# Local attention with 96 key slots for each half of the queries: scores in four quadrants of the array, transpositions by halves of the rows, the maximum subtracted for four heads at once

## The chip, the cores and the metric

The kernel runs on one core of a Trainium2 chip. The metric is the device time of one execution, in microseconds (us). Everything is fp32.

## The reference

Four blocks follow each other, each with its residual: retention attention, a mixture of experts, linear attention with a feed-forward part, and a local transformer of 6 layers. The change touches the last alone. Input is 4 sequences of 1024 positions and 128 features. Its attention layer (`shift_tokens` moves half of the features on by one position):

```python
DIM, DEPTH, HEADS, DIM_HEAD, WINDOW, QK_SCALE = 128, 6, 16, 64, 32, 8.0

def local_attention(q, k, v):        # a query sees its window of 32 keys and the one before
    ...
    mask = (it < jb) | (it > jb + w) | (jb == -1)
    sim = jnp.einsum('bhwie,bhwje->bhwij', bq, bk2) * QK_SCALE
    sim = jnp.where(mask, -jnp.finfo(sim.dtype).max, sim)
    attn = jax.nn.softmax(sim, -1)
    out = jnp.einsum('bhwij,bhwje->bhwie', attn, bv2)

def attn_layer(x, Wqkv, qs, ksc, Wo):
    ...
    q = l2norm(q) * qs
    k = l2norm(k) * ksc
    q = q * cos * scale + rotate_half(q) * sin * scale
    k = k * cos * inv + rotate_half(k) * sin * inv
    return local_attention(q, k, v) ... @ Wo

for i in range(DEPTH):
    x = attn_layer(shift_tokens(x), Wqkv[i], q_scale[i], k_scale[i], Wo[i]) + x
    x = ffn_layer(shift_tokens(x), ln_g[i], ln_b[i], W1[i], b1[i], W2[i], b2[i]) + x
```

## The kernel before

A tile is 128 positions. There are 32 tiles a layer and 192 tile passes in the phase; two tiles (`par` 0 and 1) make one turn of a loop. Each engine has a written-out order of stages for one step, and a stage has a lag: `on(scores, n, p, 3, ...)` works in step n, p on the tile that came in three steps earlier. So one step does one tile's worth of every stage, for tiles of different age. Engines meet at semaphores, and each engine takes its stages strictly in the written order. Eight banks of PSUM serve all this: 0 to 5 are shared by the table `USES` (use, bank, lag), in TensorE's order, and `free_bank` waits until the use before has been emptied.

The way of one tile:

- `turn_x`, `qk` (four matmuls of 512 columns, L2023) and `values` (two, L2029). ScalarE squares q and k (`square`, L1758); VectorE applies the rotation (`rope`, L1882 to L1884), GpSimd adds its two parts (`rope_sum`, L1668). VectorE sums the squares of each head (`sumsq`, L1891), GpSimd takes the power -1/2 (`norms`, L1677).
- Keys are multiplied by their inverse norm (`k_norm`, L1901). Queries aren't: their norm, times 8, is kept as `q_logit_scale` (`rq8`, L1898) and goes onto the scores later. `turn_qk` (L2040) transposes q and k, two heads in each of 16 transpositions of 128x128; ScalarE copies them to `qT` and `kT`.
- `scores` (L2059, L2061, L2063): queries in the rows of the output. The 128 query rows of a head see 128 key slots. For the queries 64 to 127 these are the tile's own keys; for the queries 0 to 63 they are the tile's own first 64 keys and the last 64 of the tile before. Three matmuls a head, on 64x64 of the array.
- `masked` (L1914): VectorE adds the mask and takes the row's maximum, a head at a time. Then `scale_logits` makes (score - maximum) * q_logit_scale, again a head at a time: half of the heads on VectorE (L1931), half on ScalarE (L1801, after VectorE's `neg_max`, L1923).
- `turn_logits` (L2072) transposes 16 heads, ScalarE takes the exponential (`exps`, L1809), `attend` (L2088 with `V`, L2092 with `Vx`, the values of the first window) multiplies with the values, and `dens` (L2103) sums the weights by a matmul with ones.
- The sums go over a DMA into packed form (`pack_dens`), VectorE inverts them (`inv_den`, L1938), two more DMAs spread them over the partitions (`row_dens`, `spread_dens`), GpSimd multiplies (`normalise`, L1696), and `project` (L2114) follows. Then come the residual and the feed-forward part with its layer norm (`ln_stats` L1951, `ln_rstd` L1713, `ln_apply` L1961, `turn_z` L2132, `ffn_up` L2141, `gelu`, `gate` L1968, `ffn_down` L2151, `ffn_out` L1975).

## Time and profile before

| | |
|---|---|
| median of 3 runs | 5231.76 us (5226.85 to 5243.66) |
| the profiled execution | 5248.59 us, its span 5246.7 us |
| TensorE's matmuls busy | 4847.6 us, 92% |
| VectorE busy | 4037.6 us, 77% |
| ScalarE busy | 3751.3 us, 71% |
| GpSimd busy | 3524.7 us, 67% |
| granted TensorE clock, mean | 0.985 |
| the changed phase | from about 1085 us to the end |

PE is TensorE's matmuls and PEld its weight loads, DVE is VectorE, ACT ScalarE, POOL GpSimd; SP is the queue from which the transfers are issued. Matmuls overlap in the records, so what a block of them takes is read from the start of its first to the start of the next block's first. An fp32 matmul appears as two records, a transposition as one. Each row of a group gives the number of instructions, their busy time together and the mean of one.

### The profile page before, as it was taken

To read this page: it belongs to the slowest core of one execution; us is meant where nothing else is said; L and a number is where in the kernel's file an instruction comes from. 1 tells how busy PE (TensorE), PEld (TensorE's weight loads), DVE (VectorE), ACT (ScalarE), POOL (GpSimd) and SP (SyncE) were. 2 spreads that over 40 slices of the span, in tenths; PEclk is the share of its full clock that TensorE was granted. 3 is DMA by queue.
4 is the path that set the end of the run, shared out by engine and by line. 5 is a ranking of instruction groups with operands and counts; after the bars stand their busy time and mean duration, and the time that the engine had idled before them with its cause. 6 is when DMAs were issued, how large, how long until landed. Compare 5 with 4: busy or idle time off the path is not lost.

```text
span 5246.7 us, 166280 instructions
## 1 busy us (share of the span) xinstructions
PE 4847.6 (92%) x53444; PEld 3439.5 (66%) x53444; DVE 4037.6 (77%) x14341; ACT 3751.3 (71%) x8217; POOL 3524.7 (67%) x2665
## 2 busy tenths in 40 slices
PE   8989998869999999999999999999999999999997
PEld 5767775646666666666666666666666666666665
DVE  6822224578888888888888888888888888888885
ACT  2334445448888888888888888888888888888885
POOL 4600002467777887877777787777787777877774
PEclk9989999989999999999999999999999999999998
DMA  1010000021111211112111111111121111211111
GB/s 41 0 33 0 0 0 11 1 62 37 37 37 37 58 40 37 39 37 53 41 39 39 37 51 45 37 37 37 45 53 37 38 37 37 57 39 39 37 37 45
DMA packets 165859, 186.26 MB, mean 36 GB/s; under 512 B 82481, under 2 KB 98105, under 8 KB 164633
## 3 DMA queue, kind: packets, MB, share of 16 engines
q1 hardware_dynamic: 165784, 185.33, 14.0%
q8 instruction: 40, 0.66, 0.1%
q14 instruction: 35, 0.28, 0.0%
HBM read 129.82 MB, written 3.67 MB: 25 GB/s over the span
## 4 chain that ended last, share of the span: by engine, by line
PE 39%; DVE 25%; issue 9%; POOL 4%; DVEq 2%; DMA 0%; POOLq 0%; ACT 0%; SPq 0%; ACTq 0%
DVE logits L1931 8%; DVE logits L1914 7%; PE bank L2141 5%; PE bank L2040 5%; PE bank L2023 4%; PE bank L2103 4%; PE bank L2114 3%; PE bank L2059 3%; PE bank L2088 3%; PE bank L2072 3%; POOL ln_var_eps L1710 2%; PE bank L2029 2%; DVE qk_roped L1882 2%; DVE rope_sin_part L1884 2%; DVE rope_sin_part L1883 1%
## 5 line engine op out<-in xcount | busy, mean ns | idle before, releaser
L1677 POOL TENSOR_TENSOR inv_norm<-sumsq_clamped,neg_half 128x32 f32<-128x32 f32 x192 | 1049.4, 5465 | 23.4 <-POOL sumsq_clamped L1674 15.2
L1668 POOL TENSOR_TENSOR qk_roped<-qk_roped,rope_sin_part 128x1024 f32<-128x1024 f32 x384 | 906.9, 2362 | 8.7 <-DVE rope_sin_part L1884 8.7
L2023 PE MATMUL bank<-wqk,x_shift_T 128*128 128x512 f32 x1536 | 793.9, 619 | 19.1 <-ACT x_shift_T L1741 1.1
L1801 ACT ACTIVATE logits<-logits,neg_max,q_logit_scale 128x128 f32<-128x128 f32 x1536 | 631.2, 484 | 218.9 <-DVE neg_max L1923 218.9
L1931 DVE TENSOR_SCALAR logits<-logits,row_max,q_logit_scale 128x128 f32<-128x128 f32 x1536 | 785.8, 572 | 0.2 <-issue 0.2
L2072 PE MATMUL bank<-identity,logits 128*128 128x128 f32 x3072 | 481.3, 279 | 144.2 <-DVE logits L1931 142.2
L2072 PEld LDWEIGHTS bank<-identity,logits 128*128 128x128 f32 x3072 | 349.9, 141 | 402.9 <-issue 386.2
L1696 POOL TENSOR_TENSOR attn_out_T<-attn_out_T,inv_denoms 128x512 f32<-128x512 f32 x384 | 483.8, 1280 | 188.5 <-DMA inv_denoms<-row_scratch 187.4
L1809 ACT ACTIVATE weights_T<-bank 128x512 f32<-128x512 f32 x768 | 444.8, 595 | 199.1 <-PE bank L2072 196.9
L1710 POOL TENSOR_SCALAR ln_var_eps<-ln_mean_var 128x1 f32<-128x1 f32 x192 | 145.6, 758 | 612.5 <-DVE ln_mean_var L1955 612.1
L1882 DVE TENSOR_TENSOR qk_roped<-bank,rope_tab 128x512 f32<-128x512 f32 x768 | 511.0, 665 | 8.8 <-ACT squares L1758 8.8
L2059 PEld LDWEIGHTS bank<-kT,qT 64*64 64x64 f32 x6144 | 333.5, 133 | 229.4 <-issue 229.4
L2088 PE MATMUL bank<-weights_T,v 128*64 128x96 f32 x6144 | 472.7, 264 | 0.0
L2059 PE MATMUL bank<-kT,qT 64*64 64x128 f32 x6144 | 421.0, 275 | 45.8 <-issue 43.0
L1758 ACT ACTIVATE squares<-bank 128x512 f32<-128x512 f32 x768 | 437.0, 591 | 6.1 <-PE bank L2023 6.1
L1891 DVE TENSOR_REDUCE sumsq<-squares 128x32 f32<-128x2048 f32 x192 | 437.0, 2276 | 0.0
L2088 PEld LDWEIGHTS bank<-weights_T,v 128*64 128x64 f32 x6144 | 309.7, 137 | 176.4 <-issue 176.1
L2029 PE MATMUL bank<-wv,x_shift_T 128*128 128x512 f32 x768 | 414.0, 620 | 4.0 <-DVE rope_sin_part L1884 2.7
L2040 PE MATMUL bank<-identity,qk_roped 128*128 128x128 f32 x3072 | 399.1, 273 | 1.7 <-DVE qk_roped L1901 1.7
L2061 PE MATMUL bank<-kT,qT 64*64 64x64 f32 x6144 | 397.7, 225 | 0.0
L2092 PE MATMUL bank<-weights_T,v_first_window 128*64 128x32 f32 x6144 | 395.7, 208 | 0.0
L1914 DVE CUSTOM_DVE_ANT_0 logits<-bank,mask_now 128x128 f32<-128x128 f32 x1536 | 338.4, 283 | 72.8 <-PE bank L2063 71.2
(248 smaller groups left out, 12109.1 us busy)
## 6 DMA issues: line engine op xcount, KB each, us to landing
inv_denoms<-row_scratch SPq DMA_DIRECT2D x384, 256.0 KB, 3.9
v_first_window<-v SPq DMA_DIRECT2D x383, 128.0 KB, 2.4
wqk<-in_L_ffn_Wqkv SPq DMA_DIRECT2D x6, 1024.0 KB
wv<-in_L_ffn_Wqkv SPq DMA_DIRECT2D x6, 512.0 KB
wo<-in_L_ffn_Wo SPq DMA_DIRECT2D x6, 512.0 KB
denoms_packed<-denoms_rows SPq DMA_DIRECT2D x192, 8.0 KB
row_scratch<-inv_denoms_packed SPq DMA_DIRECT2D x192, 8.0 KB, 1.4
out<-layer_x SPq DMA_DIRECT2D x4, 512.0 KB, 4.4
```

The lines of the kernel that those rows point to most:

```text
L1668: pool.tensor_tensor(t1[:, par, part], t1[:, par, part], t2[:, part], ALU.add).then_inc(u_made, 1)
L1677: pool.tensor_tensor(rn[:, par, :], ssc[:, par, :], neg_half[:, :], ALU.pow).then_inc(rn_made, 1)
L1801: e = act.activation(Sm[:, par, h, :], Sm[:, par, h, :], ACT.Identity, bias=nb[:, par, h:h + 1], scale=rq8[:, par, h:h + 1])
L1882: dve.tensor_tensor(o1, src, tab[:, par, k, :].unsqueeze(1).to_broadcast([P, 8, HD]), ALU.mult)
L1914: e = dve.tensor_tensor_reduce(out=Sm[:, par, h, :], in0=BANK[f"scores{g}"][:, i * P:(i + 1) * P], in1=m, scale=1.0, scalar=-3e38, op0=ALU ...
L1931: e = dve.tensor_scalar(Sm[:, par, h, :], Sm[:, par, h, :], mx[:, par, h:h + 1], rq8[:, par, h:h + 1], ALU.subtract, ALU.mult)
L2023: pe.matmul(BANK[f"qk{j}"][:, :], xsT[:, par, :], wqk[:, j * 512:(j + 1) * 512], start=True, stop=True).then_inc(qk_done, 1)
L2029: pe.matmul(BANK[f"values{j}"][:, :], xsT[:, par, :], wv[:, j * 512:(j + 1) * 512], start=True, stop=True).then_inc(v_done, 1)
L2040: e = pe.transpose(BANK[f"turn_qk{j}"][:, i * P:(i + 1) * P], t1[:, par, col:col + P], ident[:, :])
L2059: pe.matmul(ps[half][HD:P, i * P:(i + 1) * P], qT[rows[half], par, 4 * j + i, HD:P], kT[rows[half], par, 4 * j + i, :], start=True, stop=True)
L2072: e = pe.transpose(BANK[f"turn_logits{g}"][:, i * P:(i + 1) * P], Sm[:, par, 4 * g + i, :], ident[:, :])
L2088: pe.matmul(ps[HD * half:HD * half + HD, i * P + WIN:(i + 1) * P], V[:, par, h * HD:(h + 1) * HD], PT[:, par, 4 * g + i, WIN:P], start=Tru ...
```

## The change

- Keys are kept in one ring: `kT` has 32 + 256 slots, the copy of the last 32 keys of the tile before, then the two tiles of a pair. For each half of the queries the 96 slots are the 32 before the half and the half's own 64. `scores` does a head in two matmuls of 96 columns, one for each half of the queries, so that two heads and two halves fill four quadrants of the array.
- `masked` works on 96 columns. The logits keep 128 columns in memory; the first 32 are set once to -1e30.
- Queries are multiplied by their norm before the transposition, as the keys are (`q_norm`), and the factor 8 goes into the rotation table. `q_logit_scale`, `neg_max` and both `scale_logits` are gone; in their place VectorE subtracts the maximum for four heads in one instruction (`take_max`).
- `turn_qk` and `turn_logits` transpose 64 rows at a time, the two halves of the rows alternating, each to a bank of its own.
- `attend` takes 64 queries a matmul: the first half with `Vx`, which now holds the values in the order of the first half's slots, the second half with `V`. `dens` reads the weights in another stride. `k_prev` scales 32 slots instead of 64 a head.
- The order of every engine is written anew, with the `USES` table, and several lags are one smaller: `qk` 0 for 1, `turn_qk` 1 and 2 for 2, `scores` 2 for 3, `project` 3 for 4, `ffn_down` 5 for 6.

The diff, cut to its core:

```diff
-    kT = sb("kT", [P, 2, H // 2, P])
+    kT = sb("kT", [P, H // 2, WIN + 2 * P])
...
-    PT = sb("weights_T", [P, 2, H, P])
+    PT = sb("weights_T", [P, 2, 4, 8, HD])
...
+    ("turn_logits0", 3, 2),
+    ("turn_logits1", 5, 2),
...
-                pool.tensor_scalar(kT[:, 1, :, HD:P], kT[:, 1, :, HD:P], mask_now[:, P:P + 1], None, ALU.mult).then_inc(kprev_scaled, 1)
+                pool.tensor_scalar(kT[:, :, 0:WIN], kT[:, :, 2 * P:WIN + 2 * P], mask_now[:, SW:SW + 1], None, ALU.mult).then_inc(kprev_scaled, 1)
...
-            def scale_logits(n, par, g):
-
-                T = 2 * n + par
-                act.wait_ge(nb_made, 2 * T + g // 2 + 1)
-                for h in range(4 * g, 4 * g + 4):
-                    e = act.activation(Sm[:, par, h, :], Sm[:, par, h, :], ACT.Identity, bias=nb[:, par, h:h + 1], scale=rq8[:, par, h:h + 1])
-                e.then_inc(logits_act, 1)
...
+            def norm_heads(T, par, j, made):
+                part = t1[:, par, j * INNER:(j + 1) * INNER].rearrange("p (h d) -> p h d", d=HD)
+                dve.wait_ge(u_made, 2 * T + j + 1)
+                dve.tensor_tensor(part, part, rn[:, par, j * H:(j + 1) * H].unsqueeze(2).to_broadcast([P, H, HD]), ALU.mult).then_inc(made, 1)
+
+            def q_norm(n, par):
+                T = 2 * n + par
+                dve.wait_ge(rn_made, T + 1)
+                norm_heads(T, par, 0, qn_made)
...
-                    e = dve.tensor_tensor_reduce(out=Sm[:, par, h, :], in0=BANK[f"scores{g}"][:, i * P:(i + 1) * P], in1=m, scale=1.0, scalar=-3e38,
+                    e = dve.tensor_tensor_reduce(out=Sm[:, par, h, WIN:P], in0=BANK[f"scores{g}"][:, i * SW:(i + 1) * SW], in1=m, scale=1.0, scalar=-3e38,
...
-            def scale_logits(n, par, g):
-
+            def take_max(n, par, g):
                 T = 2 * n + par
                 dve.wait_ge(sm_made, 4 * T + g + 1)
-                dve.wait_ge(rq8_made, T + 1)
-                for h in range(4 * g, 4 * g + 4):
-                    e = dve.tensor_scalar(Sm[:, par, h, :], Sm[:, par, h, :], mx[:, par, h:h + 1], rq8[:, par, h:h + 1], ALU.subtract, ALU.mult)
-                e.then_inc(logits_dve, 1)
+                part = Sm[:, par, 4 * g:4 * g + 4, WIN:P]
+                dve.tensor_tensor(part, part, mx[:, par, 4 * g:4 * g + 4].unsqueeze(2).to_broadcast([P, 4, SW]), ALU.subtract).then_inc(logits_made, 1)
...
+                for i in range(INNER // P):
+                    col = (j // 2) * INNER + i * P
+                    for half in range(2):
+                        rows = slice(HD * half, HD * half + HD)
+                        e = pe.transpose(BANK[f"turn_qk{j + half}"][:, i * HD:(i + 1) * HD], t1[rows, par, col:col + P], ident[rows, rows])
+                e.then_inc(qk_turned, 2)
...
                 for i in range(4):
...
+                    for to in range(2):
+                        for half in range(2):
+                            lo = own - WIN + to * HD
+                            e = pe.matmul(ps[half][HD * to:HD * to + HD, i * SW:(i + 1) * SW], qT[rows[half], par, 4 * j + i, HD * to:HD * to + HD],
+                                          kT[rows[half], 4 * j + i, lo:lo + SW], start=True, stop=True)
...
+                for h in range(8):
+                    for to in range(2):
+                        rows = slice(HD * to, HD * to + HD)
+                        e = pe.transpose(BANK[f"turn_logits{2 * j + to}"][:, h * HD:(h + 1) * HD], Sm[rows, par, 8 * j + h, :], ident[rows, rows])
+                e.then_inc(logits_turned, 2)
...
+                    for to in range(2):
+                        for half in range(2):
+                            h = 8 * j + 2 * i + half
+                            e = pe.matmul(ps[HD * half:HD * half + HD, i * P + HD * to:i * P + HD * to + HD], (Vx, V)[to][:, par, h * HD:(h + 1) * HD],
+                                          PT[:, par, 2 * j + to, 4 * half + i, :], start=True, stop=True)
```

What the new order does, at two places of the loop. First TensorE, from the second block of scores to the sums of the weights. Before, in one step (`bank<-identity,logits` is a transposition of logits, L2114 the projection, L2103 the sums):

```order
L2023 MATMUL bank<-wqk,x_shift_T 128x512
L1490 REGISTER_ALU
L2072 MATMUL bank<-identity,logits 128x128 x4
L1490 REGISTER_ALU
L2023 MATMUL bank<-wqk,x_shift_T 128x512
L1490 REGISTER_ALU
L2072 MATMUL bank<-identity,logits 128x128 x4
L2114 MATMUL bank<-wo,attn_out_T 128x128 x8
L2072 MATMUL bank<-identity,logits 128x128 x4
```

And now, where L2056 is a block of scores, L2071 a transposition of logits, L2110 the projection and L2099 the sums:

```order
L2056 MATMUL bank<-kT,qT 64x96 x16
L2010 ISA
L1489 ISA
L2012 MATMUL bank<-wqk,x_shift_T 128x512
L2063 REGISTER_ALU
L1489 ISA
L2071 MATMUL bank<-identity,logits 128x64 x16
L1489 REGISTER_ALU
L2109 REGISTER_ALU
L2110 MATMUL bank<-wo,attn_out_T 128x128 x8
L2063 REGISTER_ALU
L2071 MATMUL bank<-identity,logits 128x64 x16
```

The transpositions stand in two blocks of 16 halves instead of four of four, with the projection between them. The projection is that of the tile before the one whose logits are turned, as it was.

Second VectorE, from the end of the masking of the second heads on. Before (L1931 is the scaling, L1923 `neg_max`, L1882 the first part of the rotation):

```order
L1914 ISA logits,row_max<-bank,mask 128x128
L1914 ISA row_max 128x1
L1973 REGISTER_ALU
L1975 ISA
L1975 TENSOR_TENSOR layer_x<-bank,x_mid_plus_b 128x128
L1923 SCALAR_TENSOR_TENSOR neg_max<-row_max,q_logit_scale 128x4
L1928 REGISTER_ALU
L1931 TENSOR_SCALAR logits<-logits,row_max,q_logit_scale 128x128 x4
L18 REGISTER_ALU
L1910 REGISTER_ALU
L1914 ISA logits,row_max<-bank,mask 128x128
```

And now, L1920 being the subtraction for four heads, to the end of the last heads (L1963 is `ffn_out`, L1933 the residual):

```order
L1912 ISA logits,row_max<-bank,mask 128x96
L1912 ISA row_max 128x1
L1920 TENSOR_TENSOR logits<-logits,row_max 128x4x96 x2
L1963 ISA
L1963 TENSOR_TENSOR layer_x<-bank,x_mid_plus_b 128x128
L1933 ISA
L1933 TENSOR_TENSOR x_mid<-bank,layer_x 128x128
```

The end of VectorE's step is new as well; L1890 is now there twice, for the queries and for the keys, and the inversion of the sums, L1926, opens the next step behind them:

```order
L1939 BN_STATS ln_stats<-bank 128x6
L1943 BN_AGGR ln_mean_var<-ln_stats 128x2
L1889 REGISTER_ALU
L1890 TENSOR_TENSOR qk_roped<-qk_roped,inv_norm 128x1024
L1889 REGISTER_ALU
L1890 TENSOR_TENSOR qk_roped<-qk_roped,inv_norm 128x1024
L1497 REGISTER_ALU
L1497 COMPARE_AND_BRANCH
L1926 RECIPROCAL inv_denoms_packed<-denoms_packed 128x16
```

So all of the scaling of single heads is out of VectorE's queue, and a second multiplication of 1024 elements a partition is in it.

## Rows read from the trace of the kernel before

**Rows 1.** The page's head: the span, and busy time of each engine.

```profile
span 5246.7 us, 166280 instructions
...
PE 4847.6 (92%) x53444; PEld 3439.5 (66%) x53444; DVE 4037.6 (77%) x14341; ACT 3751.3 (71%) x8217; POOL 3524.7 (67%) x2665
```

**Rows 2.** By stretches: busy us and instructions of each engine, granted clock, DMA share.

```profile
1700.00:2300.00 600.00, 567.92 (x7019) 400.88 (x7017) 517.62 (x1853) 489.03 (x1100) 475.24 (x336) 1.00 0.17 42
```

**Rows 3.** Groups by shape, 2000 to 4000 us: busy us, mean ns, idle before.

```profile
L1801 ACT ACTIVATE logits<-logits,neg_max,q_logit_scale 128x128 f32<-128x128 f32 x748 | 307.4, 484 | 103.8 <-DVE neg_max L1923 103.8
L1891 DVE TENSOR_REDUCE sumsq<-squares 128x32 f32<-128x2048 f32 x94 | 214.0, 2276 | 0.0
L2114 PEld LDWEIGHTS bank<-wo,attn_out_T 128*128 128x128 f32 x1488 | 173.5, 192 | 0.3 <-POOL attn_out_T L1696 0.3
L2072 PEld LDWEIGHTS bank<-identity,logits 128*128 128x128 f32 x1488 | 169.6, 141 | 193.3 <-issue 188.2 <-DVE row_max L1914 0.7
L1923 DVE SCALAR_TENSOR_TENSOR neg_max<-row_max,q_logit_scale 128x4 f32<-128x4 f32 x187 | 45.5, 243 | 0.0
```

**Rows 4.** Waits, 2000 to 4000 us: us in total, times, longest.

```profile
PE bank L2072 <- DVE logits L1931: 67.3, 80, 1.1
```

**Rows 5.** VectorE in order of time: start us, duration us, instruction, count.

```profile
3003.04 0.67 DVE L1882 TENSOR_TENSOR qk_roped<-bank,rope_tab 128x512 f32<-128x512 f32 x1
3003.64 0.41 DVE L1883 TENSOR_TENSOR rope_sin_part<-bank,rope_tab 128x256 f32<-128x256 f32 x1
...
3006.61 1.23 DVE L1901 TENSOR_TENSOR qk_roped<-qk_roped,inv_norm 128x1024 f32<-128x1024 f32 x1
...
3014.99 3.04 DVE L1931 TENSOR_SCALAR logits<-logits,row_max,q_logit_scale 128x128 f32<-128x128 f32 x4
...
3019.63 1.11 DVE L1931 TENSOR_SCALAR logits<-logits,row_max,q_logit_scale 128x128 f32<-128x128 f32 x4
```

**Rows 6.** GpSimd in order of time, the same step.

```profile
3015.40 2.53 POOL L1696 TENSOR_TENSOR attn_out_T<-attn_out_T,inv_denoms 128x512 f32<-128x512 f32 x2 [1.56 <-DMA inv_denoms<-row_scratch]
...
3018.49 5.46 POOL L1677 TENSOR_TENSOR inv_norm<-sumsq_clamped,neg_half 128x32 f32<-128x32 f32 x1 [0.16 <-POOL sumsq_clamped L1674]
```

**Rows 7.** TensorE's matmuls in order of time, the same step and the next.

```profile
3004.43 1.06 PE L2103 MATMUL bank<-weights_T,ones_block 128*32 128x512 f32 x8
...
3006.54 0.39 PE L2088 MATMUL bank<-weights_T,v 128*64 128x96 f32 x4
...
3007.79 1.13 PE L2029 MATMUL bank<-wv,x_shift_T 128*128 128x512 f32 x2
...
3008.94 1.04 PE L2040 MATMUL bank<-identity,qk_roped 128*128 128x128 f32 x8
3009.81 0.27 PE L2015 MATMUL bank<-identity,x_now 128*128 128x128 f32 x1
...
3014.50 0.33 PE L2059 MATMUL bank<-kT,qT 64*64 64x128 f32 x2
...
3015.60 1.98 PE L2023 MATMUL bank<-wqk,x_shift_T 128*128 128x512 f32 x4
...
3020.32 1.95 PE L2114 MATMUL bank<-wo,attn_out_T 128*128 128x128 f32 x16
3022.11 0.60 PE L2072 MATMUL bank<-identity,logits 128*128 128x128 f32 x4
3022.64 0.39 PE L2088 MATMUL bank<-weights_T,v 128*64 128x96 f32 x4
```

**Rows 8.** L491 in the first phase: its loads at 130.65 us, and over all of its runs (ns min/median/max).

```profile
130.65 0.34 PEld L491 LDWEIGHTS bank<-ret_q_by_half,ret_qk_T 32*128 32x128 f32 x8 [0.22 <-issue]
...
L491 PEld LDWEIGHTS bank<-ret_q_by_half,ret_qk_T x256: 181/184/333, 28.3 to 262.7; 32*128 32x128 f32 x128
```

**Rows 9.** SyncE's queue of transfers in order of time.

```profile
3006.28 0.60 SPq L1568 DMA_DIRECT2D denoms_packed<-denoms_rows  x1
...
3010.59 1.30 SPq L1586 DMA_DIRECT2D inv_denoms<-row_scratch  x2
```

More of the change, by code:

```diff
@@ L1716, in step @@
                 on(fetch, n, p, 0)
-                on(rope_sum, n, p, 2, 1)
-                on(normalise, n, p, 4, 0)
-                on(normalise, n, p, 4, 1)
-                on(norms, n, p, 2)
-                on(add_b2, n, p, 4)
                 on(pick_mask, n, p, 1)
-                on(ln_rstd, n, p, 4)
-                on(k_prev, n, p, 2)
                 on(rope_sum, n, p, 1, 0)
+                on(rope_sum, n, p, 1, 1)
+                on(normalise, n, p, 3, 0)
+                on(normalise, n, p, 3, 1)
+                on(k_prev, n, p, 1)
+                on(norms, n, p, 1)
+                on(ln_rstd, n, p, 3)
+                on(add_b2, n, p, 3)
             in_steps(pool, step)
@@ L2102, in dens @@
                 for g in range(4):
-                    e = pe.matmul(BANK["dens"][WIN * g:WIN * g + WIN, :], ones[:, :], PT[:, par, 4 * g:4 * g + 4, :].rearrange("p a b -> p (a b)"),
+                    e = pe.matmul(BANK["dens"][WIN * g:WIN * g + WIN, :], ones[:, :], PT[:, par, g // 2 * 2:g // 2 * 2 + 2, g % 2 * 4:g % 2 * 4 + 4, :].rearrange("p t i q -> p i t q"),
                                   start=True, stop=True)
```

260 lines of the change are left out of this document (115 added, 145 removed).

## The prediction

> **What bounds the kernel now.** I read the page first: of the span of 5246.7 us TensorE's matmuls fill 4847.6, VectorE 4037.6, ScalarE 3751.3, GpSimd 3524.7 [rows 1]. Then the table by stretches, in the part that the change touches. In 600 us of its steady state TensorE is busy for 567.9 us, VectorE for 517.6, ScalarE for 489.0, GpSimd for 475.2, at the full granted clock, so neither the clock nor the DMA (0.17 busy) is at issue [rows 2]. The length of one tile comes from a group that runs once a tile: `sumsq` ran 94 times in the 2000 us from 2000 to 4000, so a tile takes 21.3 us [rows 3]. 600 us are then 28.2 tiles, and a tile costs TensorE 20.1 us, VectorE 18.4, ScalarE 17.3, GpSimd 16.9, and leaves TensorE 1.2 us idle. With 192 tiles in the phase, 1 us a tile is 192 us.
>
> Two of the waits name what else matters. TensorE waits for VectorE's scaled logits 80 times, 67.3 us in all, 0.7 us a tile [rows 4]. The reason stands in VectorE's timeline: four scalings of one group of heads took 3.04 us at 3014.99 but 1.11 us at 3019.63, the same four instructions [rows 5]. At 3015.40 GpSimd ran its two `normalise` multiplications (2.53 us, two SBUF inputs); the fast four fell into its power, begun at 3018.49 [rows 6]. So VectorE's scaling from SBUF to SBUF stands still while GpSimd multiplies, and not while it takes the power: some 1.9 us a tile lost on the path from scores to transposed logits.
>
> **The change on TensorE.** Each step in us a tile:
> - Scores. A block of 48 matmul instructions (fp32 runs each matmul as two) took 1.10 us from 3014.50 to 3015.60 [rows 7]. The new block has 32, and each quadrant streams 4 x 96 instead of 4 x 128 columns, twice. By the count it would be 0.73 us, by columns 0.83. I take 0.78: -0.32 a block, **-0.64** a tile. Bounds: 0 and -0.74.
> - Transpositions. Two blocks of four took 0.87 us from 3008.94 to 3009.81, 0.109 each [rows 7]. Now 16 halves do this work, 64 columns each, in pairs on separate halves of the rows. No row has a transposition by half. The nearest is L491 in the first phase: eight weight loads of 128 columns, on 32 rows each, took 0.34 us together, where one of them alone lasts 0.18 [rows 8]. Row groups do load side by side. If a pair then costs its 64 columns, that is 0.055, and eight pairs cost 0.44. I take 0.48: four times -0.39, **-1.57** a tile. Bounds: -1.74, and +3.5 if all 64 halves go one behind another at 0.109.
> - Attention times values. 1.25 us from 3006.54 to 3007.79 [rows 7]. The instruction count stays at 32, the columns of each half too, but 96 and 32 become 64 and 64. A 32-column matmul is too short to cover a load of 64 columns; a 64-column one is about as long. I take 1.10: **-0.3** for two blocks, bounds 0 and -0.6. The denominators keep their four matmuls of 512 columns (1.06 us at 3004.43 [rows 7]); I cost the new stride at nothing, and a cost there would lie open.
> - Change between whole and split array. In the order this happens 10 times a tile before and 17 times after. Four logits transpositions followed by a split block take 0.53 us from 3022.11 to 3022.64 instead of 4 x 0.109 [rows 7], so 0.08 a change: **+0.55**.
>
> Sum: 20.1 - 0.64 - 1.57 - 0.3 + 0.55 = **18.1 us** of TensorE. The Trainium skill speaks against the middle of this list: "TensorEngine Tiling (Array Packing)", Key Properties, says that changing the tiling mode drains the engine. It gives no price, and the row above is what I charge.
>
> **VectorE.** The scaling goes (3.04 + 1.11), and so do `neg_max` and `q_logit_scale` (0.5). Masking drops 32 of 128 columns in 16 instructions; by the step from 256 elements (0.41) to 512 (0.67) an element costs 1.0 ns [rows 5], so -0.5. Added are four subtractions of 384 elements, 0.54 each by the same step, 0.5 from start to start, +2.0, and `q_norm`, like `k_norm` 1.23 at 3006.61 [rows 5], +1.2. 18.4 - 4.15 - 0.5 - 0.5 + 2.0 + 1.2 = 16.4. All five added ones read two SBUF tensors, so what holds the scaling up may hold them up: a subtraction that meets `normalise` loses up to 1.3 us. In the new order that delay falls ahead of `residual`, where VectorE waits for the projection anyway. If that cover is gone, it lengthens VectorE to 17.7, still under TensorE.
>
> **ScalarE** loses 8 scalings of 0.484 [rows 3]: 17.3 - 3.9 = 13.4. **GpSimd** keeps its list, the one smaller part is `k_prev`, so 16.9.
>
> **The loop through the denominators.** These are now normalised and projected one step earlier. From the end of the sums at 3005.49 [rows 7] the chain runs through the packing DMA at 3006.28, the spreading DMA at 3010.59 [rows 9], and `normalise`, which ends at 3017.93 [rows 6]: 12.4 us. Then come, in the new order, the projection (1.79 us, 3020.32 to 3022.11 [rows 7]), half the logits transpositions 0.5, a q/k matmul and a values matmul of about 0.96 each, and the next sums 1.06: 5.3. The loop needs 17.7 us a tile. It fits under 18.9, with 1.2 to spare.
>
> **From the sum to the time.** TensorE 18.1 plus idle time. Before it was 1.2, of which 0.7 was the wait for the scaled logits; that pair is gone, but all queues are now within two microseconds of each other. I take 0.8: **18.9 us a tile**, 2.4 less, 461 us over 192 tiles. The pipeline reaches back five tiles instead of six; filling and draining it is one partial step shorter, which I put at half a tile, about 10 us. The profiled execution took 5248.6 us, so 4778; the median of the runs lies 17 us (0.3%) under it, so **4765 us**.
>
> **The rivals.**
> - *The load is the bound of a transposition by halves* (chance 0.15). Both halves load 128 columns, as the whole one did. If that takes 0.109, a pair costs what one cost before, and the 1.57 is not there: 19.7 + 0.5 = 20.2 us a tile, -211 - 10, so 5010. For it: a plain load of 128 columns lasts 192 ns. Against it: the load ahead of a transposition lasts only 141 ns [rows 3], 50 ns less, so it should itself be near 0.06. The Trainium skill, "TensorE: Matmul & The Clock Gate", LDWEIGHTS (loading the stationary operand), has the load go by columns alone, P/1.2 ns, which is this rival's case; the row with 141 beside 192 speaks against one price for both kinds.
> - *A new wait takes TensorE's place* (0.15). The subtractions and both norms, 4.4 us a tile of two-input work, meet GpSimd's two-input work, `rope_sum` and `normalise`; or the denominators' loop is stretched by a late `inv_den`, which stands behind `k_norm` in VectorE's queue. With 2.3 us more in the loop a tile is 20.0 us: -250 - 10, so 4975. For it: the 3.04 us above. Against it: nothing on that path is now longer than 17.7.
> - *Slower: the halves do not overlap* (0.05). In the turns of q, k and the logits all 64 run one behind another. 20.1 - 0.64 - 0.3 + 0.55 + 3.5 + 0.5 = 23.7 us, +461, 5690. It decides from 0.145 us a pair on. L491 speaks against it [rows 8].
> - *The change gives nothing that counts* (0.03): TensorE's saving is eaten by idle time, 21.3 us remain.
> - The forecast itself: 0.62, with its own range of 18.2 to 19.5 us a tile, 4625 to 4880.
>
> **How the numbers follow.** The range takes in the forecast, the load-bound case and the new wait: 4600 (TensorE at all its lower bounds, 17.6, with 0.4 idle would be 4590) to 5020. Outside lie the last two rivals and some of the tails. A measurement here tells 0.3%, 16 us, from no change. Faster: 0.62 + 0.15 + 0.15, 0.92; same 0.02; slower 0.06.
>
> **What would show it.** Right: `sumsq` repeats every 18.9 us; a turn block of 16 halves lasts about 0.48 us and a scores block 0.78; TensorE is over 0.93 busy; no wait of TensorE for VectorE over 0.5 us a tile; subtractions of 0.5 us, some near 1.3 where they meet `normalise`. Wrong: a turn block of 0.87 (the load is the bound) or 1.7 us (no overlap); TensorE under 0.9 busy with a wait on `inv_denoms`, `ln_out` or `q_norm` in front; subtractions of over 1.5 us on average.

## Result and the profile after

The changed kernel took 5003.16 us (median of 4 runs, 4997.25 to 5016.95) against 5233.77 us before. The ratio is 0.956 with an interval of 0.9535 to 0.9588. That is 231 us less where I had forecast 467 less: the direction was right, and half of the gain is missing.

The head of the page after, answering to [rows 1]:

```profile
span 4997.2 us, 163485 instructions
...
PE 4547.9 (91%) x53444; PEld 3079.1 (62%) x53444; DVE 4018.9 (80%) x13189; ACT 3199.4 (64%) x6681; POOL 3701.4 (74%) x2666
```

TensorE has 300 us less to do and VectorE only 19 us less. The table by stretches, answering to [rows 2], with the whole steady part as a second row:

```profile
1700.00:2300.00 600.00, 558.31 (x7497) 371.40 (x7495) 548.55 (x1793) 434.77 (x930) 535.59 (x361) 0.99 0.21 51
1700.00:4100.00 2400.00, 2229.93 (x29891) 1482.78 (x29891) 2195.72 (x7182) 1736.34 (x3710) 2138.53 (x1435) 0.99 0.21 51
```

The groups by shape from 2000 to 4000 us, for the subtraction and GpSimd's scaling, and the scaling before, where its mean was 1280 ns:

```profile
L1696 POOL TENSOR_TENSOR attn_out_T<-attn_out_T,inv_denoms 128x512 f32<-128x512 f32 x188 | 236.9, 1280 | 85.6 <-DMA inv_denoms<-row_scratch 85.1
...
L1920 DVE TENSOR_TENSOR logits<-logits,row_max 128x384 f32<-128x384 f32 x400 | 371.6, 967 | 0.0
L1697 POOL TENSOR_TENSOR attn_out_T<-attn_out_T,inv_denoms 128x512 f32<-128x512 f32 x200 | 286.5, 1454 | 50.6 <-DMA inv_denoms<-row_scratch 49.3
```

A tile has four subtractions, so 400 of them in 2000 us make a tile 20.0 us long; the forecast was 18.9 and before it was 21.3. The 2400 us hold 120 tiles, which gives TensorE 18.6 us a tile and 1.4 us idle (forecast 18.1 and 0.8), VectorE 18.3 (16.4), ScalarE 14.5 (13.4), GpSimd 17.8 (16.9). So the missing 1.1 us a tile is 0.5 more work on TensorE and 0.6 more waiting. The waits over the same 2000 us, answering to [rows 4], say for whom:

```profile
PE bank L2071 <- DVE logits L1920: 108.9, 83, 1.8
DVE x_mid L1933 <- PE bank L2110: 88.0, 100, 4.5
```

TensorE's wait for VectorE's logits has not gone with the scalings. It has grown from 67.3 to 108.9 us, from 0.7 to 1.1 us a tile. One step in order of time shows how, VectorE and GpSimd first (start us, duration us), answering to [rows 5, 6]:

```profile
3208.55 1.49 DVE L1920 TENSOR_TENSOR logits<-logits,row_max 128x384 f32<-128x384 f32 x1
...
3209.97 1.61 DVE L1920 TENSOR_TENSOR logits<-logits,row_max 128x384 f32<-128x384 f32 x1
...
3212.93 0.55 DVE L1920 TENSOR_TENSOR logits<-logits,row_max 128x384 f32<-128x384 f32 x1
```

```profile
3208.36 1.27 POOL L1697 TENSOR_TENSOR attn_out_T<-attn_out_T,inv_denoms 128x512 f32<-128x512 f32 x1 [0.37 <-DMA inv_denoms<-row_scratch]
...
3209.59 1.58 POOL L1697 TENSOR_TENSOR attn_out_T<-attn_out_T,inv_denoms 128x512 f32<-128x512 f32 x1
...
3211.83 5.46 POOL L1678 TENSOR_TENSOR inv_norm<-sumsq_clamped,neg_half 128x32 f32<-128x32 f32 x1
```

In this step the two engines take turns, a whole instruction each. GpSimd's first scaling ends at 3209.63, and the first subtraction, begun at 3208.55, ends 0.41 us after that. The second scaling then waits 0.3 us for it and lasts 1.58, to 3211.17; the second subtraction ends 0.41 us after that, at 3211.58. The two took 3.03 us together; the third and the fourth take 1.01. These run in 0.55 each beside GpSimd's power, which does not hold them up. This step is a bad one, but not a rare one: over 98 tiles of the 2000 us the first subtraction lasts 1.17 us on average and the second 1.51, the third and fourth 0.59. In some tiles the scaling starts so late, after its DMA, that the first two run free. And TensorE, answering to [rows 7]:

```profile
3203.11 0.27 PE L2128 MATMUL bank<-identity,ln_out 128*128 128x128 f32 x1
3203.32 0.71 PE L2034 MATMUL bank<-identity,qk_roped 64*128 64x64 f32 x16
3203.96 0.33 PE L2004 MATMUL bank<-identity,x_now 128*128 128x128 f32 x1
...
3206.78 0.34 PE L2088 MATMUL bank<-weights_T,v_first_half 128*64 128x64 f32 x4
...
3207.86 0.94 PE L2147 MATMUL bank<-w,hidden_T 128*128 128x128 f32 x6
3208.73 0.89 PE L2056 MATMUL bank<-kT,qT 64*64 64x96 f32 x32
3209.55 1.13 PE L2012 MATMUL bank<-wqk,x_shift_T 128*128 128x512 f32 x2
3212.03 0.71 PE L2071 MATMUL bank<-identity,logits 64*128 64x64 f32 x16 [1.36 <-DVE logits L1920]
3212.68 2.05 PE L2110 MATMUL bank<-wo,attn_out_T 128*128 128x128 f32 x16
3214.88 0.71 PE L2071 MATMUL bank<-identity,logits 64*128 64x64 f32 x16 [0.16 <-ACT weights_T L1803]
```

The first block of logits transpositions waits 1.36 us for the second subtraction. The projection stands behind that block in TensorE's queue, and `residual` (L1933) behind the projection. Taking starts one from the next, a scores block lasts 0.82 us (3208.73 to 3209.55), a block of 16 halves 0.64 (3203.32 to 3203.96) and a block of attention times values 1.08 (3206.78 to 3207.86).

### The profile page after: what moved, and what is told of

It is laid out like the page before. It is cut to its first block, busy times and chain, and to the rows that moved or that the text cites. A ratio compares the mean times of both kernels' runs of the same rounds, so it can differ in the third digit from the quotient of the medians.

```text
span 4997.2 us, 163485 instructions
## 1 busy us (share of the span) xinstructions
PE 4547.9 (91%) x53444; PEld 3079.1 (62%) x53444; DVE 4018.9 (80%) x13189; ACT 3199.4 (64%) x6681; POOL 3701.4 (74%) x2666
## 3 DMA queue, kind: packets, MB, share of 16 engines
q1 hardware_dynamic: 171928, 210.41, 17.1%
## 4 chain that ended last, share of the span: by engine, by line
PE 55%; issue 9%; DVE 6%; POOL 4%; ACT 2%; DMA 1%; ACTq 0%; DVEq 0%; POOLq 0%; SPq 0%
PE bank L2012 11%; PE bank L2088 7%; PE bank L2018 7%; PE bank L2056 6%; PE bank L2071 5%; PE bank L2137 5%; DVE logits L1920 5%; PE bank L2034 4%; PE bank L2099 4%; PE bank L2147 3%; ACT weights_T L1803 2%; POOL inv_norm L1678 1%; POOL qk_roped L1668 1%; PE bank L2123 1%; PE bank L2004 1%
## 5 line engine op out<-in xcount | busy, mean ns | idle before, releaser
L1668 POOL TENSOR_TENSOR qk_roped<-qk_roped,rope_sin_part 128x1024 f32<-128x1024 f32 x384 | 904.4, 2378 | 17.1 <-DVE rope_sin_part L1878 17.1
L1920 DVE TENSOR_TENSOR logits<-logits,row_max 128x384 f32<-128x384 f32 x768 | 709.1, 962 | 0.0
L2071 PE MATMUL bank<-identity,logits 64*128 64x64 f32 x6144 | 277.2, 229 | 241.0 <-DVE logits L1920 209.4
L1790 ACT ACTIVATE attn_out_T<-bank 128x512 f32<-128x512 f32 x384 | 229.3, 597 | 415.4 <-PE bank L2088 415.4
L2071 PEld LDWEIGHTS bank<-identity,logits 64*128 64x128 f32 x6144 | 233.8, 140 | 423.2 <-issue 421.8
L1890 DVE TENSOR_TENSOR qk_roped<-qk_roped,inv_norm 128x1024 f32<-128x1024 f32 x384 | 455.9, 1228 | 25.2 <-POOL inv_norm L1678 23.4
L2110 PE MATMUL bank<-wo,attn_out_T 128*128 128x128 f32 x3072 | 411.4, 288 | 20.1 <-POOL attn_out_T L1697 19.7
L2088 PE MATMUL bank<-weights_T,v_first_half 128*64 128x64 f32 x6144 | 398.1, 228 | 0.0
L2110 PEld LDWEIGHTS bank<-wo,attn_out_T 128*128 128x128 f32 x3072 | 371.8, 197 | 36.3 <-POOL attn_out_T L1697 16.8
L2088 PE MATMUL bank<-weights_T,v 128*64 128x64 f32 x6144 | 379.4, 222 | 0.0
L2056 PE MATMUL bank<-kT,qT 64*64 64x96 f32 x12288 | 343.2, 249 | 2.0 <-ACT kT L1784 1.1
```

The source lines that it names most:

```text
L1668: pool.tensor_tensor(t1[:, par, part], t1[:, par, part], t2[:, part], ALU.add).then_inc(u_made, 1)
L1920: dve.tensor_tensor(part, part, mx[:, par, 4 * g:4 * g + 4].unsqueeze(2).to_broadcast([P, 4, SW]), ALU.subtract).then_inc(logits_made, 1)
L2056: e = pe.matmul(ps[half][HD * to:HD * to + HD, i * SW:(i + 1) * SW], qT[rows[half], par, 4 * j + i, HD * to:HD * to + HD], kT[rows[half], ...
L2071: e = pe.transpose(BANK[f"turn_logits{2 * j + to}"][:, h * HD:(h + 1) * HD], Sm[rows, par, 8 * j + h, :], ident[rows, rows])
L2088: e = pe.matmul(ps[HD * half:HD * half + HD, i * P + HD * to:i * P + HD * to + HD], (Vx, V)[to][:, par, h * HD:(h + 1) * HD], PT[:, par, 2 ...
L2110: e = pe.matmul(BANK["project"][:, 0:DIM], OT[:, par, k, :], wo[:, k, :], start=(k == 0), stop=(k == INNER // P - 1))
```

## Experiments

The rate of each kernel below is counted as above, from how often a subtraction or `sumsq` ran in the same 2000 us. Theory L: the subtractions and the scaling hold each other up, and the transposition waits for it. The rival P: TensorE's own work, above all the halves, is what is missing. The rival D: the loop of the denominators with its transfers sets the pace. The ratios measured are all to the kernel before, to which the changed kernel stands at 0.956; those expected for `masks_first`, `no_subtract`, `no_normalise` and `whole_turns` are to the changed kernel, and the text below gives these four in that form too.

**Cut either side of the meeting short.** `no_subtract` subtracts from one column of each head only, `no_normalise` scales one column only; both leave that much of the computation out.

```diff
-                part = Sm[:, par, 4 * g:4 * g + 4, WIN:P]
+                part = Sm[:, par, 4 * g:4 * g + 4, WIN:WIN + 1]
```

```diff
-                part = OT[:, par, 4 * j:4 * j + 4, :].rearrange("p a b -> p (a b)")
-                pool.tensor_tensor(part, part, rden[:, par, j, :], ALU.mult).then_inc(ot_made, 1)
+                part = OT[:, par, 4 * j:4 * j + 4, :].rearrange("p a b -> p (a b)")[:, 0:1]
+                pool.tensor_tensor(part, part, rden[:, par, j, 0:1], ALU.mult).then_inc(ot_made, 1)
```

> The changed kernel with the subtraction cut to one column of each head; 95 of 96 logits keep their maximum, so its output is not the reference's. It takes some 3.4 us of VectorE's time out of each tile, the held-up part with it, and leaves TensorE's work whole. Theory L: TensorE then sets the pace at the sum of its blocks, 18.0 to 18.4 us a tile: 4680 us, ratio 0.935. Theory P: TensorE sets the pace already, ratio over 0.985. Theory D: the denominators' loop was 17.7 us by its parts before; if it has grown to 20.0 nothing changes, ratio over 0.985.

> The changed kernel with GpSimd's normalisation cut to one column, so its output is not the reference's. GpSimd's two multiplications of 1.45 us are gone, and with them what the subtractions meet, 2.7 us of the denominators' loop too. Theory L: all subtractions last 0.55 to 0.6 us, a tile takes about 19.0 us: 4810 us, ratio 0.96. Theory D: the loop is 2.7 us shorter, ratio 0.93 or under. Theory P: ratio over 0.99.

Measured: 0.9115 (0.9099 to 0.913) and 0.9087 (0.9072 to 0.9102), both 18.8 us a tile; of the changed kernel's time that is 0.953 and 0.950. L had given 0.935 and 0.96. The first missed, TensorE's own work being 18.5 us and not 18.0 to 18.4; the second lies between L and D, which had 0.93 or under. P and D had over 0.985 for the first and are out by it: the scaling and the transfers are whole there, and a tile takes 18.8 us all the same. With the scaling gone the full-sized subtractions take 0.56 us, and TensorE is busy for 98.5% of the steady part. The groups and the stretch of `no_normalise`:

```profile
L1920 DVE TENSOR_TENSOR logits<-logits,row_max 128x384 f32<-128x384 f32 x426 | 220.9, 560 | 0.0
```

```profile
1700.00:4100.00 2400.00, 2364.66 (x32008) 1572.72 (x32010) 2153.22 (x7684) 1857.04 (x3972) 2013.61 (x1537) 1.00 0.23 54
```

So the meeting costs 1.2 us a tile, and without its cost TensorE sets the pace at 18.5 us of work and 0.3 idle. Shortening one side alone could be read as VectorE or GpSimd having less to do. That both give the same 18.8, one with GpSimd's full load and one with VectorE's, speaks for the meeting. `no_subtract` does not end the meeting, it only bounds what it costs. VectorE's subtractions of one column, two at 2204.27 and two at 2241.40, and the scalings that begin at 2204.00:

```profile
2204.27 1.09 DVE L1920 TENSOR_TENSOR logits<-logits,row_max 128x4 f32<-128x4 f32 x2
...
2241.40 0.28 DVE L1920 TENSOR_TENSOR logits<-logits,row_max 128x4 f32<-128x4 f32 x2
```

```profile
2204.00 2.50 POOL L1697 TENSOR_TENSOR attn_out_T<-attn_out_T,inv_denoms 128x512 f32<-128x512 f32 x2 [0.30 <-DMA inv_denoms<-row_scratch]
```

Two instructions of four elements a partition take 0.28 us, and 1.09 when the first comes 0.27 us into a scaling. How long the held-up instruction is by itself does not matter; it waits for the other's end.

**The masks first.** VectorE masks all four groups and subtracts then, which should move the subtractions past the scaling.

```diff
-                on(take_max, n, p, 2, 0)
-                on(take_max, n, p, 2, 1)
                 on(masked, n, p, 2, 2)
                 on(masked, n, p, 2, 3)
+                on(take_max, n, p, 2, 0)
+                on(take_max, n, p, 2, 1)
```

> The changed kernel with one thing moved: VectorE masks all four groups of heads first and then subtracts the four maxima; before that it subtracts after every second group. Theory L (the subtractions stand still while GpSimd normalises, and the transposition of the logits, with the projection behind it, waits): in the changed kernel the first two subtractions, which begin just as GpSimd starts to normalise, last 1.17 and 1.47 us on average instead of 0.55; now the masking of the last two groups (1.4 us, not held up) falls into that time, the mean subtraction drops from 0.96 to about 0.65 us, TensorE's wait for them from 1.1 to under 0.5 us a tile, and a tile takes 19.3 instead of 20.0 us: 4870 us, ratio 0.973. Theory P (TensorE's own work fills the tile) and theory D (the loop of the denominators with its transfers sets it): no change, ratio 0.995 to 1.005.

Measured: 1.0162 (1.0143 to 1.0182), slower than the kernel before, and 1.063 of the changed kernel, 21.5 us a tile. No theory had that: L gave 0.973, P and D about 1. The subtractions do fall to 612 ns on average, but TensorE waits longer for them, because the first of them now stands behind the masks of scores that TensorE makes late. VectorE's and then TensorE's timeline, one step:

```profile
3237.74 2.05 DVE L1920 TENSOR_TENSOR logits<-logits,row_max 128x384 f32<-128x384 f32 x4
```

```profile
3239.30 0.71 PE L2071 MATMUL bank<-identity,logits 64*128 64x64 f32 x16 [2.12 <-DVE logits L1920]
3239.95 3.01 PE L2110 MATMUL bank<-wo,attn_out_T 128*128 128x128 f32 x16
```

The wait is 2.12 us. The projection behind it takes 3.01 us instead of 2.05, at a granted clock of 0.65. Over the 2000 us the mean granted clock is 0.96 where the changed kernel has 0.99. Of the 1.5 us a tile that this order costs, TensorE's busy time takes 0.7 (1788.7 us for 93 tiles, against 1855.3 for 100) and its idle time 0.8. So part of the loss is the clock, and only the rest is the later end of the subtractions. What starts the transposition is when the second subtraction ends, not how long it takes.

**Whole transpositions again**, with and without the scaling. `whole_turns` turns 128 rows at once, four per bank, in the changed kernel; `free_whole_turns` does so in `no_normalise`.

```diff
-                    for half in range(2):
-                        rows = slice(HD * half, HD * half + HD)
-                        e = pe.transpose(BANK[f"turn_qk{j + half}"][:, i * HD:(i + 1) * HD], t1[rows, par, col:col + P], ident[rows, rows])
+                    e = pe.transpose(BANK[f"turn_qk{j + i // 4}"][:, i % 4 * P:(i % 4 + 1) * P], t1[:, par, col:col + P], ident[:, :])
```

> The changed kernel with q, k and the logits transposed with all 128 rows at once again, 4 transpositions to a bank; scores, subtraction and order stay. A turn of eight is 0.87 us instead of 0.64, four turns a tile: TensorE has 0.9 us more work. Theory P: a tile takes 0.9 us more, 5176 us, ratio 1.035. Theory L: TensorE had 1.9 us of idle and stalls a tile, and only the two turns of logits lie in the path that goes back and forth with VectorE: 0.3 to 0.5 us more, 5060 to 5100 us, ratio 1.012 to 1.02. Theory D: no change to 1.01.

> The changed kernel with the scaling cut to one column, and the transpositions as 128 rows at once as in the kernel before (the scores in quadrants and the four-head subtraction stay). With the scaling there, whole transpositions cost 0.4 us a tile. Theory L says that TensorE sets the pace at 18.7 us once the scaling is gone; then 6 blocks at 0.87 instead of 12 half blocks at 0.64 between them for the same 32 transpositions weigh in full, 0.6 to 1.0 us a tile: 19.3 to 19.7 us, ratio 0.930 to 0.950 (against 0.9087 with halves). Rival M (TensorE is not the bound even then): 0.0 to 0.3 us a tile, ratio 0.909 to 0.923.

Measured: 0.9715 (0.9699 to 0.9731), 1.016 of the changed kernel and 0.4 us a tile more, as L said; and 0.9252 (0.9232 to 0.9273), 19.2 us, 0.45 more than `no_normalise`. The second missed: the value lies between the two expectations. The blocks themselves last as long as expected, and a single transposition shows where some of their gain may go. TensorE in `whole_turns`:

```profile
3211.47 1.04 PE L2033 MATMUL bank<-identity,qk_roped 128*128 128x128 f32 x8
3212.35 1.02 PE L2019 MATMUL bank<-wv,x_shift_T 128*128 128x512 f32 x2
3213.21 0.27 PE L2125 MATMUL bank<-identity,ln_out 128*128 128x128 f32 x1
3213.32 1.04 PE L2033 MATMUL bank<-identity,qk_roped 128*128 128x128 f32 x8
```

A block of eight whole ones lasts 0.88 us here, so the four blocks of halves save 4 x 0.24, some 0.95. But L2125 ahead of a whole block takes 0.11 us until the next start, while the same step ahead of a block of halves took 0.2 (L2128 from 3203.11 to 3203.32). I read this as the cost of a change between whole and split array, about 0.1, and the halves bring more such changes. Of 0.95 some 0.45 arrives; that the changes make up the whole of the other 0.5 is not shown.

**The kernel before without its scaling.** The same cut in the kernel before (its line 1696).

> The kernel before with the scaling of attention's output on GpSimd cut to one column of four heads (so the output leaves that scaling out). It tells how much of the change's worth the scaling took. Theory L: the kernel before had such a loss too but a smaller one, since its four-head VectorE instruction was the masking alone; its period falls from 21.3 to 20.1 to 20.6 us, ratio 0.95 to 0.97, so that without the scaling on either side the change is worth 1.4 to 1.9 us a tile. Rival N (the scaling disturbs only the changed kernel): period 21.2 or more, ratio 0.99 to 1.0, and the whole forecast 2.4 us was in the change.

Measured: 0.9612 (0.9591 to 0.9633), 20.2 us a tile. Its scalings of single heads on VectorE (L1931) met GpSimd's scaling too, at 1.1 us a tile. Their rows from 2000 to 4000 us, in the kernel before and in this run:

```profile
L1931 DVE TENSOR_SCALAR logits<-logits,row_max,q_logit_scale 128x128 f32<-128x128 f32 x748 | 384.2, 574 | 0.0
...
L1931 DVE TENSOR_SCALAR logits<-logits,row_max,q_logit_scale 128x128 f32<-128x128 f32 x792 | 220.4, 343 | 0.0
```

The expectation had the masking in that place; it is the scalings that shrink. So without scaling on either side the change is worth 20.2 - 18.8, 1.4 us; with it, 21.3 - 20.0, 1.3. The change neither removed nor much worsened the old meeting. The prediction had written of it "that pair is gone".

**Subtract from the accumulation bank, a head at a time.** The operand is then the score in the bank and the mask in SBUF. `psum_subtract` does it for all four groups, `hybrid_subtract` for the first two. (The kernel before did not do this, as the first expectation has it: its scalings read the masked scores in SBUF.)

```diff
-        EMPTIED[f"scores{j}"] = [(sm_made, 4, j + 1)]
+        EMPTIED[f"scores{j}"] = [(logits_made if j < 2 else sm_made, 4, j + 1)]
...
+                if g < 2:
+                    m = mask_now[:, 0:SW] if par == 0 else mask[:, 4, 0:SW]
+                    for i in range(4):
+                        h = 4 * g + i
+                        e = dve.scalar_tensor_tensor(Sm[:, par, h, WIN:P], BANK[f"scores{g}"][:, i * SW:(i + 1) * SW], mx[:, par, h:h + 1], m, ALU.subtract, ALU.add)
+                    e.then_inc(logits_made, 1)
+                    return
```

> The subtraction no longer reads and writes the same on-chip block for four heads: sixteen instructions of one head each (scores in the accumulation bank minus the head's maximum, plus the mask) take the place of the four of L1920, as the kernel before did it. Theory L (the four-head subtraction on VectorE and the scaling on GpSimd stretch each other when they meet, and the scores' transposition waits for it): each small subtraction takes 0.17 to 0.30 us whether the scaling runs or not, the scaling comes back from 1.45 to about 1.3 us, and the tile period falls from 20.0 to 19.0 to 19.3 us: ratio 0.920 to 0.935. Rival M (the wait is one of plain VectorE work, of which sixteen small instructions have no less, 16 x 0.2 = 3.2 us against 3.9): no faster than the changed kernel by more than 0.2 us a tile, ratio 0.948 to 0.957.

> The per-head subtraction from the accumulation bank for the first two groups of heads alone, which meet the scaling; the four-head one stays for the last two, which do not meet it and take 0.6 us each. Theory L: the first two groups cost about 0.8 us each instead of 1.2 and 1.5, the last two 0.55 each, so 2.7 us a tile instead of 3.9, and the period falls to 18.9 to 19.1 us, TensorE's own: ratio 0.913 to 0.925. Rival M: as psum_subtract, 0.948 to 0.957. If this beats psum_subtract by less than 0.3%, what VectorE does in sum no longer matters and TensorE sets the pace.

Measured: 0.9667 (0.9648 to 0.9686), 20.4 us, and 0.9254 (0.9236 to 0.9271), 19.2 us. The second is at the edge of what L gave, the first missed both expectations. In both, the scaling is back at 1.27 us and eight small subtractions take 1.9 us whether it runs or not: this form does not meet it. VectorE and GpSimd in `hybrid_subtract`:

```profile
3207.24 1.90 DVE L1923 SCALAR_TENSOR_TENSOR logits<-bank,row_max,mask 128x96 f32<-128x96 f32 x8
```

```profile
3207.32 2.50 POOL L1697 TENSOR_TENSOR attn_out_T<-attn_out_T,inv_denoms 128x512 f32<-128x512 f32 x2 [0.34 <-DMA inv_denoms<-row_scratch]
```

`psum_subtract` missed by a side effect that I had not costed. The banks of the scores are now held until the subtraction, and the projection uses the bank of `scores2`. TensorE in `psum_subtract`, and its wait over 2000 us, which the profile puts half to the subtraction and half to nothing that it shows:

```profile
3213.04 0.71 PE L2074 MATMUL bank<-identity,logits 64*128 64x64 f32 x16
3215.10 2.02 PE L2113 MATMUL bank<-wo,attn_out_T 128*128 128x128 f32 x16 [1.35 <-issue]
```

```profile
PE bank L2113 <- issue: 62.2, 46, 1.4
PE bank L2113 <- DVE logits L1922: 61.9, 48, 1.4
```

The wait in front of the transposition is gone and another of 1.35 us stands in front of the projection, 1.3 us a tile by the two rows.

**The same instructions, one group at a time.** If only the meeting counts, it is enough to move one subtraction ahead of it.

```diff
                 on(masked, n, p, 2, 0)
-                on(masked, n, p, 2, 1)
                 on(take_max, n, p, 2, 0)
+                on(masked, n, p, 2, 1)
                 on(take_max, n, p, 2, 1)
```

`hybrid_one_by_one` is this order in `hybrid_subtract`; `hybrid_second_only` is this order with the subtraction from the bank for the second group alone.

> The changed kernel with VectorE's order mask 0, subtraction 0, mask 1, subtraction 1 in place of mask 0, mask 1, subtractions 0 and 1; the instructions are the same. In the changed kernel both of these subtractions begin after GpSimd's scaling has begun and take 3.03 us together. Theory L (each subtraction pays only while the scaling runs): the first one now runs 0.7 us earlier, mostly ahead of the scaling, and takes about 0.6 us; the second still meets it, 1.2 to 1.6. The pair's end comes 0.8 to 1.1 us earlier and the period falls from 20.0 to 19.0 to 19.5 us, ratio 0.918 to 0.938. Rival Q (what counts is the number of subtractions ahead of the transposition, not when they run): sum and period as in the changed kernel, 0.953 to 0.959.

> The version with the per-head subtraction from the accumulation bank for the first two groups (ratio 0.9254), in the order mask 0, subtraction 0, mask 1, subtraction 1. There TensorE waited 0.32 us a tile for bank 1, which the first group's subtraction holds until 0.95 us after the second group's masking. Theory B (that wait is on the path): the bank comes free 0.7 us earlier, the wait goes, and the period falls from 19.1 to 18.75 to 18.95 us, ratio 0.909 to 0.919. Rival C (TensorE's stay is taken up by the next wait, since the subtractions' end does not move): 19.1 us, ratio 0.923 to 0.928.

> The same order, with the per-head subtraction for the second group of heads alone, the only one that then meets the scaling; the first is a four-head subtraction, ahead of the scaling. If it runs free (0.55 us in place of four of 0.225), VectorE has 0.35 us less and the transposition of the logits is ready 0.35 us earlier, and bank 1 is free after the masking. Theory L and B: period 18.7 to 18.9 us, ratio 0.907 to 0.918, at least as good as hybrid_one_by_one. Rival C: 0.923 to 0.928. If the first subtraction still meets the scaling's start (above 0.9 us on average), it lies 0.3 to 0.6 us a tile above hybrid_one_by_one.

Measured: `one_by_one` 0.9242 (0.9215 to 0.9268), 19.1 us a tile, with not one instruction changed. VectorE, GpSimd (whose rotation sums and scalings these are) and TensorE in it:

```profile
3210.80 0.74 DVE L1920 TENSOR_TENSOR logits<-logits,row_max 128x384 f32<-128x384 f32 x1
...
3212.29 0.81 DVE L1920 TENSOR_TENSOR logits<-logits,row_max 128x384 f32<-128x384 f32 x1
```

```profile
3206.43 4.70 POOL L1668 TENSOR_TENSOR qk_roped<-qk_roped,rope_sin_part 128x1024 f32<-128x1024 f32 x2
...
3211.32 1.36 POOL L1697 TENSOR_TENSOR attn_out_T<-attn_out_T,inv_denoms 128x512 f32<-128x512 f32 x1 [0.19 <-DMA inv_denoms<-row_scratch]
```

```profile
3213.45 0.71 PE L2071 MATMUL bank<-identity,logits 64*128 64x64 f32 x16 [0.27 <-issue]
```

The first subtraction begins before the scaling. It lasts 0.74 and not 0.55 because it meets the end of the rotation sum: that ends at 3211.13, and the subtraction 0.41 us later. The second comes late in the first scaling, which ends at 3212.68, and is done 0.42 us after that, at 3213.10. It pays only the rest of the instruction that it runs into: 0.74 + 0.81 in place of 1.49 + 1.61. On average over the tiles the two take 0.65 and 1.05 us in place of 1.17 and 1.51. My expectation of 1.2 to 1.6 for the second was too high for that reason. TensorE's wait of 1.36 us is 0.27, and over the 2000 us its waits for the subtractions are 17.1 us in place of 108.9.

`hybrid_one_by_one` got worse, 0.9345 (0.9318 to 0.9373), outside both expectations. The wait for bank 1 is gone, but TensorE now waits 0.71 us in the step shown by its trace for the second group's last subtraction:

```profile
3203.50 0.71 PE L2078 MATMUL bank<-identity,logits 64*128 64x64 f32 x16 [0.71 <-DVE logits L1923]
```

There was little to win: the 0.32 us for bank 1 stood in every second tile only (15.8 us in 2000, 52 times). And the order has a price. VectorE in `hybrid_one_by_one`:

```profile
3199.59 0.25 DVE L1912 CUSTOM_DVE_ANT_0 logits<-bank,mask 128x96 f32<-128x96 f32 x1
...
3200.29 0.08 DVE L1912 DVE_READ_ACCUMULATOR2_ANT row_max<- 128x1 f32 x1
3200.41 0.99 DVE L1923 SCALAR_TENSOR_TENSOR logits<-bank,row_max,mask 128x96 f32<-128x96 f32 x4
...
3202.15 0.99 DVE L1923 SCALAR_TENSOR_TENSOR logits<-bank,row_max,mask 128x96 f32<-128x96 f32 x4
```

Each lot of four begins 0.12 us after the read of the group's last maximum. In `hybrid_subtract` the eight follow the masks without that gap. From the start of the first mask to the end of the last subtraction it is 3.55 us here (3199.59 to 3203.14) and 3.31 there (3205.83 to 3209.14). That is 0.24 us more, and by the ratios the tile is 0.25 us longer. This stretch orders all the runs that change nothing but the form and the place of the subtractions, `psum_subtract` with its held banks aside. Each value is a mean over the tiles from 2000 to 4000 us, and the last three ratios lie within each other's intervals:

| run | first mask to end of second subtraction, us | ratio |
|---|---|---|
| `masks_first` | 5.08 | 1.0162 |
| the changed kernel | 4.02 | 0.9562 |
| `hybrid_one_by_one` | 3.55 | 0.9345 |
| `hybrid_subtract` | 3.31 | 0.9254 |
| `one_by_one` | 3.27 | 0.9242 |
| `hybrid_second_only` | 3.21 | 0.9225 |

`hybrid_second_only` gives 0.9225 (0.9197 to 0.9253), no different from `one_by_one` within the intervals; its expectation of under 0.918 missed. It, `one_by_one` and `hybrid_subtract` all beat the changed kernel by 3.2 to 3.5%, and the simplest of them is the one that swaps two lines.

## Why the prediction was half right

**TensorE's 18.1 us** was 18.6, or 18.5 undisturbed. *Scores* -0.64: measured 1.10 to 0.82 a block, -0.56. *Attention times values* -0.3: 1.25 to 1.08, -0.34. *Transpositions* -1.57: the mis-sized term. A block of 16 halves lasts 0.64 us, not 0.48, which makes -0.92, and 0.65 us of the expected gain is not there. I had priced a pair at 0.06, from its 64 columns; it takes 0.08. The halves do overlap, so neither the 1.7 us rival nor the 0.87 of the load-bound rival came; the truth lies between my value and the second. *Changes of array mode* +0.55: what is left of the sum, 18.6 - 20.1 + 0.56 + 0.92 + 0.34, is +0.3. That part of them is already inside the measured blocks is likely but not shown.

**VectorE's 16.4 us, and the step that failed.** The prediction saw that a subtraction which meets `normalise` loses up to 1.3 us, and then wrote: "In the new order that delay falls ahead of `residual`, where VectorE waits for the projection anyway." That cover does not exist. The projection stands behind the logits transposition in TensorE's queue, and that transposition waits for the delayed subtractions; a delay of VectorE delays the projection too, and `residual` with it. I had followed what waits on VectorE but not what stands between on TensorE. Also, both of the first two subtractions meet the scaling, not one. In the step shown that costs VectorE 3.03 - 1.01, 2.0 us; on average it is 4 x (0.967 - 0.560), 1.6 us a tile, and 1.2 of it reach the period, by `no_normalise`. The four subtractions take 3.9 us where 2.0 were forecast, and that is VectorE's whole miss, 18.3 for 16.4.

**The idle 0.8 us** rested on "that pair is gone": the pair was gone, its successor stood in the same place, again read and wrote SBUF, and TensorE idled 1.4 us. Where the meeting is removed, the idle time is 0.3, and TensorE's extra 0.4 brings the tile to 18.8: my 18.9, out of two errors against each other.

**The rivals.** "A new wait takes TensorE's place", 20.0 us a tile and 4975, is the one that came, at 20.0 and 5003; its chance of 0.15 was too small for something that [rows 4 to 6] showed at work in the kernel before. That its 20.0 came out is luck in part: it was worked out from 2.3 us more in the denominators' loop, and what came was the meeting. It named these subtractions, and both norms as well, against GpSimd's rotation sum and the scaling. Of these two the subtractions meet the scaling alone in the changed kernel; they meet the rotation sum only once they are moved forward, in `one_by_one`. The norms meet something else, the two small instructions of the layer norm:

```profile
3219.54 2.36 DVE L1890 TENSOR_TENSOR qk_roped<-qk_roped,inv_norm 128x1024 f32<-128x1024 f32 x2
```

```profile
3219.69 1.16 POOL L1711 TENSOR_SCALAR ln_var_eps<-ln_mean_var 128x1 f32<-128x1 f32 x1 [2.40 <-DVE ln_mean_var L1943]
3220.94 1.40 POOL L1714 TENSOR_TENSOR ln_rstd<-ln_var_eps,neg_half 128x1 f32<-128x1 f32 x1
```

Here it is GpSimd that waits: `ln_var_eps` lasts 0.23 us when no norm runs beside it. The denominators' loop fits as forecast: `no_subtract` has it whole and takes 18.8 us a tile, and in the changed kernel the projection waited for the scaling only 8 times in 2000 us, 8.8 us in all.

**ScalarE** has 14.5 in place of 13.4. Some 0.6 of that is a slip in my sum: 8 x 0.484 counts the overlap of neighbours twice, while the group in [rows 3] was busy for 307.4 us, 3.3 a tile and not 3.9. **GpSimd** has 17.8 in place of 16.9: 0.35 is the two longer scalings, 0.6 the layer norm's two instructions (1.00 and 1.36 us in place of 0.76 and 0.99), and `k_prev` gives 0.2 back. Neither engine is TensorE's rival for the pace; GpSimd acts on it through the meeting.

**What would show it.** The turn block of 0.48 (0.64), TensorE over 0.93 busy (0.929), no wait on VectorE over 0.5 us a tile (1.1) and subtractions of 0.5 us (0.97 on average) were named ahead as the signs; all fell short, the share by a hair, the others by far, and these point to the two causes. Of the signs named for "wrong" none came: no turn block of 0.87, no TensorE under 0.9, no mean subtraction over 1.5. A list made for other failures could not catch this one.

## What to carry to other kernels

When an engine is held up by another one's instruction, "it waits there anyway" must be checked through every queue between: here the cover waited for the very work that was delayed. Where a stall comes from two instructions that cannot run side by side, try to move one of them before you rewrite anything: here 0.7 us was enough. In this kernel the operands decided whether they collided, the order whether they met. And a change that puts in the stalled instruction's place another one that collides in the same way keeps the stall.

## What the runs showed of the hardware

- VectorE's four-head subtraction (two SBUF operands, 384 elements) and GpSimd's multiplication (512 elements) exclude each other nearly by whole instructions: 0.55 us alone, 1.49 and 1.61 when it arrives 0.2 and 0.4 us into the other, 0.81 when it arrives 0.97 us into it. The Trainium skill, "SBUF — State Buffer", Who interferes with whom, says so of a VectorE instruction with two SBUF inputs, and that the one which comes second fully blocks; the trace agrees but for some 0.14 us: 0.41 of the 0.55 us remain after the other's end.
- An instruction of four elements a partition is held up as well: a pair of 0.28 us took 1.09 in `no_subtract`.
- It goes both ways: `ln_var_eps` on GpSimd, 0.23 us by itself, took 1.16 beside VectorE's multiplication of 1024 elements.
- The form with its first operand in the accumulation bank is free of it (0.225 us from start to start beside the scaling), as the same section of the Trainium skill has it for at most one SBUF input.
- GpSimd's power, 5.46 us long and also of two SBUF operands, did not hold up the subtractions: they ran in 0.55 us inside it (3212.93, inside the power begun at 3211.83). The same section of the Trainium skill has the lock held for the whole instruction, which does not cover this, and the measurement decides.
- Half-row transpositions in fp32 cost 0.08 us a pair where a whole one costs 0.11. A single transposition takes 0.2 us to the next start ahead of a block of halves and 0.11 ahead of a block of whole ones.
- In `masks_first` TensorE idled for 2.12 us, and the granted clock was 0.65 over the projection behind it, between the levels of 1.2 and 2.4 GHz, which then took 3.01 us in place of 2.05. In the step before it the engine idled for 1.91 us, and the projection took 2.05.
